# Second message pass of a four-layer graph network: sums kept in PSUM, message as a maximum, and the column numbers read from PSUM

## The chip, the cores and the metric

The kernel runs on one core of one Trainium2 chip. The metric is device time in microseconds of one launch, the median of several.

## The reference

3125 nodes of 256 features pass through four graph layers over 53125 edges, sorted by destination. The change acts on the first two. Each adds its result to `x`.

```python
def _L0_gnn_ref(node_in, edge_attr, edge_len_emb, ...):       # layer 0
    ...
    messages = msg_ang * msg_rad                               # four products per edge, weighted
    agg = jax.ops.segment_sum(messages, edge_dst, num_segments=node_in.shape[0])
    return agg / np.float32(np.sqrt(NUM_NEIGHBORS))

def _L1_gnn_ref(x, W1, b1, W2, b2, nn_index, k):               # layer 1, the second pass
    src = nn_index[0]
    tgt = nn_index[1]
    x_i = x[tgt]
    x_j = x[src]
    feat = jnp.concatenate([x_i, x_j - x_i], axis=-1)
    h = jax.nn.relu(feat @ W1 + b1)
    msg = h @ W2 + b2
    out = jax.ops.segment_sum(msg, tgt, num_segments=num_nodes)
    deg = jax.ops.segment_sum(jnp.ones((msg.shape[0], 1), dtype=msg.dtype), tgt, num_segments=num_nodes)
    return out / (deg + 1e-08)
...
h = jnp.maximum(_layernorm(x, axis=-1), 0.0)
x = x + _L1_gnn_ref(h, L1_gnn_W1, L1_gnn_b1, L1_gnn_W2, L1_gnn_b2, edge_index, 16)
```

## The kernel before

Nodes lie in 25 windows of 128 (one node to a partition), edges in 440 tiles of 128, each tile within one window. Per layer a node stage computes rows of all nodes into a table in DRAM, and an edge pass gathers the source row of each edge with an indirect DMA that GpSimd issues, then sums them by destination with a product by a one-hot matrix (edge by local destination). In the first pass (layer 0) VectorE makes four weighted one-hots per tile in one instruction and the sums stay in four PSUM slots, which ScalarE fills and empties per window. In the second pass (layer 1) the node part `v` of the destination is kept as three bf16 parts V0, V1, V2 and spread to the edges by three products with the turned one-hot; TensorE turns it, ScalarE copies it out, VectorE adds the gathered row `u`, ScalarE applies relu, TensorE multiplies with the one-hot into a PSUM bank, and VectorE adds that bank to `acc` in SBUF. Each engine runs a loop of eight tiles per iteration there, while the first pass is unrolled. Before it (`n1`) the parts and the table are made, behind it (`p1`) `acc` is turned and multiplied with W2.

Of the kernel before, what the change touches and what calls it, by code (L numbers as in the profile page):

```python
# [25 lines left out]
P = 128  # L26
# [4 lines left out]
U = 8  # L31
# [120 lines left out]
def gnn_kernel(nc, x, src, dst, attr10, attr4, ew, w00, w11, w01, w10, fc1, fc2, W1, b1, W2, b2,  # L152
               gW, att_s, att_d, gbias, ggam, gbet, eps3, w1, b31, g1, be1, w2, b32, g2, be2, out):
    with ExitStack() as ctx:
# [10 lines left out]
        tab2 = nc.dram_tensor("tab2", (N, D + HEADS), F32, kind="Internal").ap()  # L165
        x_d = nc.dram_tensor("x_d", (N, D), F32, kind="Internal").ap()
# [26 lines left out]
        iota_i = sb("iota_i", [P, P], I32)  # L193
        ones = sb("ones", [P, P])
# [130 lines left out]
        with nc.Block() as block:  # L325
# [30 lines left out]
            @block.gpsimd  # L356
            def _(pool):
                pool.iota(iota_i[:, :], [[1, P]], base=0, channel_multiplier=0).then_inc(s_p, 1)
                pool.iota(tile_i, [[1, NT]], base=0, channel_multiplier=0).then_inc(s_p, 1)
                pool.memset(ident[:, :], 0.0).then_inc(s_p, 1)  # L360
                pool.wait_ge(s_p, 3)
                pool.affine_select(out=ident[:, :], in_=ident[:, :], compare_op=ALU.not_equal, fill=1.0,
                                   base=0, pattern=[[-1, P]], channel_multiplier=1).then_inc(s_p, 1)

            @block.vector
            def _(dve):
# [45 lines left out]
                dve.wait_ge(s_p, 4)  # L412
                dve.tensor_copy(iota_n[:, :], iota_i[:, :])
                ch.link(dve.tensor_copy(tile_f, tile_i))
# [301 lines left out]
        s_xd = sem("x_parked")  # L716
        s_idx = sem("sources_as_indices")
# [23 lines left out]
        def in_slot(pe, s_begun, w):  # L741
            pe.wait_ge(s_begun, (w & 31) + 1)
            return bass.ds(w & (SLOTS - 1), 1)

        def zero_slots(s_zeroed):
# [4 lines left out]
        def windows_in_slots(act, s_zeroed, s_products, s_begun, s_kept, begin, keep):  # L750
            act.wait_ge(s_zeroed, SLOTS)
            for w in range(SLOTS):
                begin(w, w).then_inc(s_begun, 1)
            for a in range(0, NW, 5):
                last = nc.values_load_multi_w_load_instructions(ends[0:1, a:a + 5], engines=ACT_ONLY, min_val=1, max_val=NT)[1]
                for w in range(a, a + 5):
                    act.wait_ge(s_products, last[w - a] if w < NW - 1 else NT)
                    keep(w, w % SLOTS).then_inc(s_kept, 1)
                    if w + SLOTS < NW:
                        act.wait_ge(s_kept, w + 1)  # L760
# [5 lines left out]
        def weight(n):  # L766
# [5 lines left out]
        s_zeroed, s_rec, s_dl, s_ohb, s_oh, s_mm, s_begun, s_kept = sems(  # L772
            "e0", "zeroed", "records", "local", "onehot", "weighted_onehots", "products", "window_begun", "window_kept")
# [8 lines left out]
        with nc.Block() as block:  # L782
# [16 lines left out]
            def _(dve):  # L799
                def prepare(m):  # L800
# [7 lines left out]
                    dve.tensor_tensor(ohb[:, b:b + 4, :], iota_n[:, :].rearrange("p (a n) -> p a n", a=1).to_broadcast([P, 4, P]),  # L808
                                      rec[:, m:m + 4, DST:DST + 1].to_broadcast([P, 4, P]), ALU.is_equal).then_inc(s_ohb, 1)

                prepare(0)
# [10 lines left out]
            def _(pe):  # L822
                mm = nc.tensor.matmul
                zero_slots(s_zeroed)
                for n in range(NT):
# [7 lines left out]
                    bank = one(ps[:, in_slot(pe, s_begun, ws[u]), :])  # L833
# [9 lines left out]
            def _(act):  # L843
# [11 lines left out]
                windows_in_slots(act, s_zeroed, s_mm, s_begun, s_kept, begin, keep)  # L855
# [12 lines left out]
        vt = ring[:, 5:7, :]  # L868
        rdeg = sb("rdeg", [P, NW])
# [12 lines left out]
        s_st = [s_st, sem("n1_stored_1")]  # L882
        with nc.Block() as block:
            @block.sync
            def _(sp):
# [4 lines left out]
                sp.dma_start(x_d[(NW - 1) * P:N, :], xs[0:LAST, NW - 1, :]).then_inc(s_xd, 16)  # L890
                def step(w, u, i):
# [5 lines left out]
                sp.wait_ge(s_w, 48)  # L897
# [3 lines left out]
            def _(dve):  # L901
                norm_stats(dve, nm, xs)
                dve.wait_ge(s_w, 48)
# [15 lines left out]
                def rest(w, u):  # L919
                    dve.wait_ge(s_v0, w + 1)  # L920
                    dve.tensor_tensor(vt[:, u, :], vt[:, u, :], one(V0[:, bass.ds(w, 1), :]), ALU.subtract).then_inc(s_r, 1)

                def third(w, u):
                    dve.wait_ge(s_v1, w + 1)
                    dve.wait_ge(s_xd, 32)
                    dve.tensor_tensor(one(V2[:, bass.ds(w, 1), :]), vt[:, u, :], one(V1[:, bass.ds(w, 1), :]),
                                      ALU.subtract).then_inc(s_v2, 1)
# [20 lines left out]
            def _(act):  # L948
# [6 lines left out]
                def first_part(w, u):  # L955
                    act.wait_ge(s_vk, w + 1)
                    act.activation(one(V0[:, bass.ds(w, 1), :]), vt[:, u, :], ACT.Copy).then_inc(s_v0, 1)

                def second_part(w, u):
                    act.wait_ge(s_r, w + 1)  # L960
                    act.activation(one(V1[:, bass.ds(w, 1), :]), vt[:, u, :], ACT.Copy).then_inc(s_v1, 1)
# [17 lines left out]
            @block.gpsimd  # L979
            def _(pool):  # L980
                accumulate_clear(pool, s_clr, HID, 1)

            @block.tensor
            def _(pe):
                pe.wait_ge(s_wd, 1)
# [23 lines left out]
        s_oh, s_t, s_tk, s_x, s_za, s_z, s_q, s_acc = sems(  # L1009
            "e1", "onehot", "turned", "turned_kept", "expanded", "hidden_sum", "hidden",  # L1010
            "products", "added")
        hidden_rows = [buf[:, k, 0:HID] for buf in (turned, stage) for k in range(2)]
        oht1 = ohk[:, :, 0, :].bitcast(BF16)[:, :, 0:P]
        g0 = in_deep
        with nc.Block() as block:
# [3 lines left out]

            @block.scalar  # L1020
            def _(act):
                def relu(m, u):
                    act.wait_ge(s_za, m + 1)
                    z = hidden_rows[u % 4]
                    act.activation(z, z, ACT.Relu).then_inc(s_z, 1)  # L1025
                def step(n, u, it):
                    act.wait_ge(s_t, n + 1)
                    wait_at_least(act, s_x, n - 1)
                    act.activation(oht1[:, u % 2, :], ps[:, u % 2, 0:P], ACT.Copy).then_inc(s_tk, 1)  # L1029
                    if lagged(n, 1):  # L1030
                        relu(n - 1, (u - 1) % U)
                over_tiles(act, step)
                relu(NT - 1, U - 1)

            @block.vector
            def _(dve):
                state = {}
                def hidden(m, u, it):
                    dve.wait_ge(s_x, m + 1)
                    dve.wait_ge(s_g[u], g0[u] + 16 + it * 16)  # L1040
                    wait_at_least(dve, s_q, m - 3)
                    dve.tensor_tensor(hidden_rows[u % 4], ps[:, 2 + u % 2, :], ring[:, u, :], ALU.add).then_inc(s_za, 1)  # L1042
                def add(m, u):
                    dve.wait_ge(s_q, m + 1)
                    wait_at_least(dve, s_acc, m)
                    a = one(acc[:, bass.ds(state["w"][(u + 5) % U], 1), 0:HID])
                    dve.tensor_tensor(a, a, ps[:, 4 + u % 4, :], ALU.add).then_inc(s_acc, 1)  # L1047
                def step(n, u, it):
                    if u == 0:
                        state["w"] = window_values(DVE_ONLY, n, 5)  # L1050
                    wait_at_least(dve, s_q, n + 1 - U)
                    dve.tensor_scalar(oh[:, u, :], iota_n[:, :], local(n), None, ALU.is_equal).then_inc(s_oh, 1)
                    if lagged(n, 2):
                        hidden(n - 2, (u - 2) % U, it if u > 1 else it - 1)
                    if lagged(n, 5):
                        add(n - 5, (u - 5) % U)
                over_tiles(dve, step)
                hidden(NT - 2, U - 2, NT // U - 1)
                hidden(NT - 1, U - 1, NT // U - 1)
                state["w"] = window_values(DVE_ONLY, NT, 5)  # L1060
                for k in (5, 4, 3, 2, 1):
                    add(NT - k, U - k)

            @block.tensor
            def _(pe):
                state = {}
                def products(m, u):
                    pe.wait_ge(s_z, m + 1)
                    wait_at_least(pe, s_acc, m - 3)
                    nc.tensor.matmul(ps[:, 4 + u % 4, :], oh[:, u, :], hidden_rows[u % 4],  # L1070
                                     start=True, stop=True).then_inc(s_q, 1)
                def step(n, u, it):
                    if u == 0:
                        state["w"] = window_values(PE_ONLY, n, 0)
                    pe.wait_ge(s_oh, n + 1)
                    wait_at_least(pe, s_tk, n - 1)
                    nc.tensor.transpose(ps[:, u % 2, 0:P], oh[:, u, :], ident[:, :]).then_inc(s_t, 1)
                    if lagged(n, 3):
                        products(n - 3, (u - 3) % U)
                    pe.wait_ge(s_tk, n + 1)  # L1080
                    wait_at_least(pe, s_za, n - 1)
                    for k, part in enumerate((V0, V1, V2)):
                        last = nc.tensor.matmul(ps[:, 2 + u % 2, :], oht1[:, u % 2, :], one(part[:, bass.ds(state["w"][u], 1), :]),  # L1083
                                                start=(k == 0), stop=(k == 2))
                    last.then_inc(s_x, 1)
                over_tiles(pe, step)
                for k in (3, 2, 1):
                    products(NT - k, U - k)
# [4 lines left out]
        s_cp, s_tp, s_tk, s_mm, s_t1, s_x = sems("p1", "sums_kept", "turned", "turned_kept", "products", "biased", "added")  # L1093
        with nc.Block() as block:
            @block.sync
            def _(sp):
# [5 lines left out]
                sp.wait_ge(s_w, 64)  # L1102
# [828 lines left out]
```

## Time and profile before

| what | value |
|---|---|
| time, median of 3 | 3555.81 us (3550.78 to 3557.89) |
| profiled execution | 3552.73 us, span 3550.6 us, mean granted clock 0.815 |
| first pass | about 203 to 808 us of the span |
| node stage before the second pass | about 808 to 945 us |
| second pass | about 947 to 1708 us |
| behind it | about 1710 to 1775 us |
| the rest: layers 2 and 3 | to the end |
| busy share of the whole span | PE 83%, DVE 69%, ACT 34%, POOL 49% |

PE is TensorE, PEld its weight loads, DVE VectorE, ACT ScalarE, POOL GpSimd. L1042 is line 1042 of the kernel before. "Idle before" is the idle time of that engine just ahead of the instructions, with what ended it; "issue" means that nothing in the profile ended it. PEclk is the granted TensorE clock as a share of the full 2.4 GHz.

### The profile page before, as it was taken

What the parts mean: (1) busy time and instruction counts of PE and PEld (TensorE: products, weight loads), DVE (VectorE), ACT (ScalarE), POOL (GpSimd) and SP (SyncE); (2) the same over time, 40 slices, a digit from 0 to 9 for tenths busy, and PEclk for the clock granted to TensorE, in tenths of its full rate; (3) what the DMA queues carried; (4) which work ended last, traced back from release to release, by engine and by line L of the source; (5) the groups of instructions that cost most, each with busy time, mean ns of one, the idle gap of its engine ahead of it and who ended that gap; (6) DMA issues with size and microseconds to landing.
All of it is one profiled execution on the core that took longest, in us unless ns stands there. A gap on an engine that the chain in (4) does not pass through costs nothing. (4 is left out here: it accounts for less than half of the span.)

```text
span 3550.6 us, 63826 instructions
## 1 busy us (share of the span) xinstructions
PE 2939.7 (83%) x12283; PEld 1928.4 (54%) x12341; DVE 2456.3 (69%) x6308; ACT 1219.2 (34%) x3766; POOL 1756.0 (49%) x1770
## 2 busy tenths in 40 slices
PE   4779999997899999999958999888996188887875
PEld 2568888883344444444646777767774033333334
DVE  6756666665588888888758888888888633323247
ACT  3500000003455555555335555666553300000015
POOL 0057777771255555555035454555451077777700
PEclk9889999998999999999977666777665566657578
DMA  3157777773355555555222222222221133333321
GB/s 111 57 154 198 196 196 195 199 187 107 101 152 153 150 152 150 153 151 147 62 80 71 66 69 66 70 71 69 67 67 23 60 105 104 105 105 105 103 26 36
DMA packets 208916, 394.09 MB, mean 111 GB/s; under 512 B 94487, under 2 KB 116169, under 8 KB 208679
## 3 DMA queue, kind: packets, MB, share of 16 engines
q0 software_dynamic: 112640, 347.94, 35.1%
q1 hardware_dynamic: 95234, 44.58, 4.5%
q8 instruction: 57, 0.93, 0.1%
q14 instruction: 55, 0.45, 0.0%
q10 hardware_dynamic: 930, 0.18, 0.0%
HBM read 365.15 MB, written 27.40 MB: 111 GB/s over the span
## 5 line engine op out<-in xcount | busy, mean ns | idle before, releaser
L726 POOL DMA_INDIRECT edges<-tab,edges x880 | 833.7, 947 | 739.5 <-DVE stage L1042 207.0
L726 POOL DMA_INDIRECT acc<-tab,edges x440 | 465.8, 1059 | 330.3 <-DVE edges L802 196.8
L1723 PE MATMUL ps<-edges,oh 128*128 128x256 f32 x880 | 458.3, 636 | 101.3 <-DMA edges<-tab,edges 34.6
L814 DVE SCALAR_TENSOR_TENSOR big<-iota_n,edges 128x512 f32<-128x512 f32 x440 | 329.5, 751 | 176.0 <-PE ps L839 171.6
L1709 DVE TENSOR_SCALAR oh<-iota_n,edges 128x128 f32<-128x128 f32 x440 | 165.2, 377 | 397.2 <-PE ps L1723 383.6
L1723 PEld LDWEIGHTS ps<-edges,oh 128*128 128x128 f32 x880 | 203.4, 281 | 356.4 <-issue 354.7
L837 PEld LDWEIGHTS ps<-acc,big 128*128 128x128 f32 x2640 | 366.3, 192 | 23.1
L837 PE MATMUL ps<-acc,big 128*128 128x128 f32 x2640 | 367.7, 276 | 0.0
L835 PE MATMUL ps<-acc,big 128*128 128x256 f32 x880 | 303.0, 426 | 55.7 <-DMA acc<-tab,edges 17.9
L1047 DVE TENSOR_TENSOR acc<-acc,ps 128x512 f32 x440 | 298.3, 678 | 2.2 <-PE ps L1070 1.4
L1520 PEld LDWEIGHTS ps<-stage,big 128*128 128x128 f32 x880 | 213.7, 322 | 88.9 <-ACT stage L1361 64.8
L1083 PE MATMUL ps<-big,ohk 128*128 x825 | 251.0, 380 | 4.6 <-ACT ohk L1029 1.8
L1319 POOL DMA_INDIRECT edges<-tab,edges x152 | 152.4, 1003 | 186.0 <-PE ps L1515 130.7
L1400 DVE TENSOR_TENSOR acc<-tmp,ps 128x264 f32 x440 | 188.0, 427 | 74.4 <-PE ps L1515 57.3
L1070 PE MATMUL ps<-turned,oh 128*128 128x512 f32 x440 | 230.4, 605 | 0.0
L1520 PE MATMUL ps<-stage,big 128*128 128x16 f32 x880 | 192.0, 349 | 43.5 <-ACT stage L1361 43.5
L1070 PE MATMUL ps<-stage,oh 128*128 128x512 f32 x440 | 225.3, 594 | 1.2 <-DVE acc L1047 1.2
L1083 PEld LDWEIGHTS ps<-big,ohk 128*128 128x128 bf16 x880 | 85.1, 97 | 253.2 <-issue 250.8
L1319 POOL DMA_INDIRECT acc<-tab,edges x144 | 144.3, 1002 | 138.0 <-PE ps L1515 128.8
L851 ACT ACTIVATE xs<-ps 128x192 f32<-128x192 f32 x25 | 8.3, 331 | 589.6 <-PE ps L839 568.0
L1319 POOL DMA_INDIRECT big<-tab,edges x144 | 142.1, 987 | 135.4 <-PE ps L1515 123.4
L1025 ACT ACTIVATE stage<-stage 128x512 f32<-128x512 f32 x220 | 138.7, 630 | 170.6 <-DVE stage L1042 170.6
(287 smaller groups left out, 5683.3 us busy)
## 6 DMA issues: line engine op xcount, KB each, us to landing
edges<-tab,edges POOLq DMA_INDIRECT x1032
tab<-edges SPq DMA_DIRECT2D x48, 256.0 KB, 2.0
acc<-tab,edges POOLq DMA_INDIRECT x584
edges<-rec_d SPq DMA_DIRECT2D x440, 4.0 KB
tab<-big SPq DMA_DIRECT2D x24, 132.0 KB
x_d<-xs SPq DMA_DIRECT2D x1, 3072.0 KB
tab<-big SPq DMA_DIRECT2D x3, 1024.0 KB
xs<-in_x SPq DMA_DIRECT2D x4, 640.0 KB
```

Of the source, the lines that this page charges most:

```text
L726: pool.indirect_dma_start(rows_at[:, u, 0:width], None, table, bass.IndirectOffsetOnAxis(reci[:, n, SRC:SRC + 1], 0)).then_inc(s_g[u], 16)
L814: dve.scalar_tensor_tensor(ohc[:, n % KD, :, :], iota_n[:, :].rearrange("p (a n) -> p a n", a=1).to_broadcast([P, 4, P]), rec[:, n, DST:DS ...
L835: mm(to, k[:, 0, :], rows8[:, 1:8:2, :], start=False, stop=True, skip_group_check=True)
L837: mm(to[:, m:4:3 - m, :], k[:, 1 + m, :], rows8[:, 0:3 + 2 * m:2 + 2 * m, :], start=False, stop=True, skip_group_check=True)
L1047: dve.tensor_tensor(a, a, ps[:, 4 + u % 4, :], ALU.add).then_inc(s_acc, 1)
L1070: nc.tensor.matmul(ps[:, 4 + u % 4, :], oh[:, u, :], hidden_rows[u % 4], start=True, stop=True).then_inc(s_q, 1)
L1083: last = nc.tensor.matmul(ps[:, 2 + u % 2, :], oht1[:, u % 2, :], one(part[:, bass.ds(state["w"][u], 1), :]), start=(k == 0), stop=(k == 2))
L1319: pool.indirect_dma_start(ring2[b][:, u, :], None, tab2, bass.IndirectOffsetOnAxis(reci[:, n, SRC:SRC + 1], 0)).then_inc(s_g2[b], 16)
L1400: dve.tensor_tensor(a, tmp[:, :], ps[:, 6 + u % 2, 0:GQ], ALU.add).then_inc(s_acc, 1)
L1520: last = nc.tensor.matmul(ps[:, 4, 16 * u:16 * u + 16], oh2[b][:, u, :], fl[:, 16 * u:16 * u + 16], start=True, stop=True)
L1709: dve.tensor_scalar(oh[:, u, :], iota_n[:, :], local(n), weight(n), ALU.is_equal, ALU.mult).then_inc(s_oh, 1)
L1723: nc.tensor.matmul(one(ps[:, at, 0:D]), oh[:, u, :], ring[:, u, 0:D], start=False, stop=True, skip_group_check=True).then_inc(s_q, 1)
```

## The change

In the second pass the sums stay in the four PSUM slots, as in the first one. Each slot begins as degree times `v`, from `acc`, which the node stage now fills. Because relu(u + v) = max(u, -v) + v, the parts are stored with their signs turned, VectorE takes the maximum of `-v` and `u` in one instruction, and relu, the add to `acc` and the clearing of `acc` go. The turned one-hots are no longer made by TensorE and ScalarE: the destinations are written to DRAM as a bf16 list, read back spread over all partitions (eight tiles to a transfer) and compared with the partition number, 1024 columns to an instruction. Plain one-hots are made for four tiles at a time. The pass is unrolled. In both passes the row of column numbers that one-hots are compared with is read from a PSUM bank. In the stage behind, TensorE turns `acc` directly and ScalarE takes the copy that VectorE made.

```diff
+        iota_ps = ps[:, 7, 0:P]
+        iota_four = iota_ps.rearrange("p (a n) -> p a n", a=1).to_broadcast([P, 4, P])
...
# first pass, VectorE (4 tiles of plain one-hots, and the weighted ones of one tile)
-                    dve.tensor_tensor(ohb[:, b:b + 4, :], iota_n[:, :].rearrange("p (a n) -> p a n", a=1).to_broadcast([P, 4, P]),
+                    dve.tensor_tensor(ohb[:, b:b + 4, :], iota_four,
                                       rec[:, m:m + 4, DST:DST + 1].to_broadcast([P, 4, P]), ALU.is_equal).then_inc(s_ohb, 1)
...
+                dve.tensor_copy(iota_ps, iota_n[:, :]).then_inc(s_iota, 1)
...
-                    dve.scalar_tensor_tensor(ohc[:, n % KD, :, :], iota_n[:, :].rearrange("p (a n) -> p a n", a=1).to_broadcast([P, 4, P]),
+                    dve.scalar_tensor_tensor(ohc[:, n % KD, :, :], iota_four,
...
# node stage
+                sp.dma_start(dl_d.rearrange("(t q) e -> q t e", q=QT), dstT.rearrange("q (t e) -> q t e", t=4)).then_inc(s_w, 16)
...
-                    act.activation(one(V0[:, bass.ds(w, 1), :]), vt[:, u, :], ACT.Copy).then_inc(s_v0, 1)
+                    act.activation(one(acc[:, bass.ds(w, 1), :]), vt[:, u, :], ACT.Copy, scale=deg[:, bass.ds(w, 1)])
+                    act.activation(one(V0[:, bass.ds(w, 1), :]), vt[:, u, :], ACT.Copy, scale=-1.0).then_inc(s_v0, 1)
...
-                accumulate_clear(pool, s_clr, HID, 1)
...
# second pass, the new form
+        XB = 3
...
+            def _(sp):
+                for k in range(NT // U):
+                    wait_at_least(sp, s_oht, k - 1)
+                    sp.dma_start(dlb[:, k % 2, :], dl_d[U * k:U * (k + 1), :].rearrange("(o t) e -> o (t e)", o=1)
+                                 .to_broadcast([P, U * P])).then_inc(s_dlb[k % 2], 16)
...
+                def begin(w, k):
+                    return act.activation(ps[:, k, :], acc[:, w, :], ACT.Copy)
+
+                def keep(w, k):
+                    return act.activation(acc[:, w, :], ps[:, k, :], ACT.Copy)
+                windows_in_slots(act, s_q, 1, begin, keep)
...
+                def turned_one_hots(k):
+                    dve.wait_ge(s_dlb[k % 2], 16 * (k // 2 + 1))
+                    wait_at_least(dve, s_x, U * (k - 1))
+                    dve.tensor_scalar(oht1[:, k % 2, :], dlb[:, k % 2, :], iota_p[:, :], None, ALU.is_equal).then_inc(s_oht, 1)
+
+                def one_hots(m):
+                    wait_at_least(dve, s_q, m + 4 - U)
+                    dve.tensor_tensor(oh[:, m % U:m % U + 4, :], iota_four,
+                                      rec[:, m:m + 4, DST:DST + 1].to_broadcast([P, 4, P]), ALU.is_equal).then_inc(s_oh, 1)
...
+                for n in range(NT):
+                    dve.wait_ge(s_x, n + 1)
+                    dve.wait_ge(s_g[n % U], g0[n % U] + 16 + n // U * 16)
+                    wait_at_least(dve, s_q, n - 3)
+                    dve.tensor_tensor(hidden_rows[n % 4], ps[:, SLOTS + n % XB, :], ring[:, n % U, :], ALU.max).then_inc(s_za, 1)
+                    if n % 4 == 2 and n + 2 < NT:
+                        one_hots(n + 2)
+                    if n % U == 3 and n + 5 < NT:
+                        turned_one_hots((n + 5) // U)
...
+                def expand(n):
+                    if n % U == 0:
+                        ws.update(enumerate(windows_of_tiles(n), n))
+                        pe.wait_ge(s_oht, n // U + 1)
+                    wait_at_least(pe, s_za, n + 1 - XB)
+                    b = n // U % 2
                     for k, part in enumerate((V0, V1, V2)):
+                        last = nc.tensor.matmul(ps[:, SLOTS + n % XB, :], oht1[:, b, P * (n % U):P * (n % U + 1)],
+                                                one(part[:, bass.ds(ws[n], 1), :]), start=(k == 0), stop=(k == 2))
                     last.then_inc(s_x, 1)
...
+                def products(m):
+                    pe.wait_ge(s_za, m + 1)
+                    if m % 4 == 0:
+                        pe.wait_ge(s_oh, m // 4 + 1)
+                    nc.tensor.matmul(one(ps[:, in_slot(pe, ws[m], 1), :]), oh[:, m % U, :], hidden_rows[m % 4],
+                                     start=False, stop=True, skip_group_check=True).then_inc(s_q, 1)
+                for n in range(NT + 2):
+                    if n < NT:
+                        expand(n)
+                    if n >= 2:
+                        products(n - 2)
...
# stage behind
-                        last = nc.tensor.transpose(ps[:, u, P * t:P * (t + 1)], stage[:, u, P * t:P * (t + 1)], ident[:, :])
+                        last = nc.tensor.transpose(ps[:, u, P * t:P * (t + 1)], acc[:, w, P * t:P * (t + 1)], ident[:, :])
```

## Rows read from the trace of the kernel before

**Rows 1.** Windows: busy us (x instructions) of each engine, PEclk, DMA share, GB/s
```profile
280.00:780.00 500.00, 464.19 (x3292) 420.27 (x3291) 344.29 (x639) 20.95 (x117) 388.33 (x366) 1.00 0.73 196
...
960.00:1640.00 680.00, 649.97 (x2306) 287.58 (x2356) 577.49 (x1179) 350.79 (x786) 371.65 (x394) 1.00 0.53 152
```
**Rows 2.** Timeline, second pass: start us, busy us, what [idle before]
```profile
1149.87 1.02 PE L1070 MATMUL ps<-stage,oh 128*128 128x512 f32 x2
...
1151.38 0.27 PE L1077 MATMUL ps<-ident,oh 128*128 128x128 f32 x1
...
1151.49 1.02 PE L1070 MATMUL ps<-turned,oh 128*128 128x512 f32 x2
...
1153.72 0.32 PE L1077 MATMUL ps<-ident,oh 128*128 128x128 f32 x1 [0.56 <-issue]
```
**Rows 3.** Groups of the first pass, 300 to 800 us: busy, mean ns | idle before
```profile
L726 POOL DMA_INDIRECT acc<-tab,edges x365 | 387.5, 1062 | 111.7 <-issue 101.8 <-PE ps L839 9.1 <-DVE edges L802 0.7
...
L814 DVE SCALAR_TENSOR_TENSOR big<-iota_n,edges 128x512 f32<-128x512 f32 x364 | 272.7, 751 | 146.6 <-PE ps L839 143.2 <-issue 0.9
```

More of the change, by code:

```diff
@@ L165, in gnn_kernel @@
         tab2 = nc.dram_tensor("tab2", (N, D + HEADS), F32, kind="Internal").ap()
+        dl_d = nc.dram_tensor("dl_d", (NT, P), BF16, kind="Internal").ap()
         x_d = nc.dram_tensor("x_d", (N, D), F32, kind="Internal").ap()
@@ L193, in gnn_kernel @@
         iota_i = sb("iota_i", [P, P], I32)
+        iota_p = sb("iota_p", [P, 1])
         ones = sb("ones", [P, P])
@@ L363, in _ @@
                                    base=0, pattern=[[-1, P]], channel_multiplier=1).then_inc(s_p, 1)
+                pool.iota(idx[:, 0:1], [[1, 1]], base=0, channel_multiplier=1).then_inc(s_p, 1)
             @block.vector
@@ L411, in _ @@
                 dve.tensor_scalar(wB[MUL:P, 7 * MUL:8 * MUL], w11raw[MUL:P, :], INV_SQRT3, None, ALU.mult).then_inc(s_wl, 1)
-                dve.wait_ge(s_p, 4)
+                dve.wait_ge(s_p, 5)
                 dve.tensor_copy(iota_n[:, :], iota_i[:, :])
+                dve.tensor_copy(iota_p[:, :], idx[:, 0:1])
                 ch.link(dve.tensor_copy(tile_f, tile_i))
@@ L716, in gnn_kernel @@
         s_xd = sem("x_parked")
+        s_iota = sem("iota_in_psum")
+        iota_ps = ps[:, 7, 0:P]
+        iota_four = iota_ps.rearrange("p (a n) -> p a n", a=1).to_broadcast([P, 4, P])
         s_idx = sem("sources_as_indices")
@@ L739, in windows_of_tiles, with in_slot, zero_slots @@
             return nc.values_load_multi_w_load_instructions(win[0:1, bass.ds(n + U, U)], engines=PE_ONLY)[1]
-        def in_slot(pe, s_begun, w):
-            pe.wait_ge(s_begun, (w & 31) + 1)
+        s_zeroed, s_begun, s_kept = sems("window", "slots_zeroed", "begun", "kept")
+        def in_slot(pe, w, layer):
+            pe.wait_ge(s_begun, (w & 31) + (1 + layer * NW))
             return bass.ds(w & (SLOTS - 1), 1)
-        def zero_slots(s_zeroed):
+        def zero_slots():
             for k in range(SLOTS):
@@ L748, in zero_slots, with windows_in_slots @@
                                  start=True, stop=True).then_inc(s_zeroed, 1)
-        def windows_in_slots(act, s_zeroed, s_products, s_begun, s_kept, begin, keep):
-            act.wait_ge(s_zeroed, SLOTS)
+        def windows_in_slots(act, s_products, layer, begin, keep):
+            act.wait_ge(s_zeroed, SLOTS * (layer + 1))
             for w in range(SLOTS):
@@ L759, in windows_in_slots @@
                     if w + SLOTS < NW:
-                        act.wait_ge(s_kept, w + 1)
+                        act.wait_ge(s_kept, layer * NW + w + 1)
                         begin(w + SLOTS, w % SLOTS).then_inc(s_begun, 1)
@@ L767, in weight @@
             return one(rec[:, bass.ds(n, 1), EWT:EWT + 1])
-        s_zeroed, s_rec, s_dl, s_ohb, s_oh, s_mm, s_begun, s_kept = sems(
-            "e0", "zeroed", "records", "local", "onehot", "weighted_onehots", "products", "window_begun", "window_kept")
+        s_rec, s_dl, s_ohb, s_oh, s_mm = sems(
+            "e0", "records", "local", "onehot", "weighted_onehots", "products")
         deg = sb("deg", [P, NW])
@@ L823, in _ @@
                 mm = nc.tensor.matmul
-                zero_slots(s_zeroed)
+                zero_slots()
                 for n in range(NT):
@@ L832, in _ @@
                     pe.wait_ge(s_g[n % RD], 16 + n // RD * 16)
-                    bank = one(ps[:, in_slot(pe, s_begun, ws[u]), :])
+                    bank = one(ps[:, in_slot(pe, ws[u], 0), :])
                     k, to, rows8 = ohc[:, n % KD], by_block(bank[:, 0:D], 4), by_block(deep[:, n % RD, :], 8)
@@ L854, in keep @@
                     return act.activation(deg[:, w:w + 1], ps[:, k, D:D + 1], ACT.Copy)
-                windows_in_slots(act, s_zeroed, s_mm, s_begun, s_kept, begin, keep)
+                windows_in_slots(act, s_mm, 0, begin, keep)
         W1r = wbig[:, 0:4 * HID].rearrange("p (k f) -> p k f", k=4)
@@ L868, in gnn_kernel @@
         vt = ring[:, 5:7, :]
+        QT = NT // 4
+        dstT = oh[0:QT, 0:2, :].bitcast(BF16).rearrange("p a n -> p (a n)")
         rdeg = sb("rdeg", [P, NW])
@@ L882, in gnn_kernel @@
         s_st = [s_st, sem("n1_stored_1")]
+        s_dt, s_dtk = sems("n1", "destinations_turned", "destinations_kept")
         with nc.Block() as block:
@@ L890, in _ @@
                 sp.dma_start(x_d[(NW - 1) * P:N, :], xs[0:LAST, NW - 1, :]).then_inc(s_xd, 16)
+                sp.wait_ge(s_dtk, 1)
+                sp.dma_start(dl_d.rearrange("(t q) e -> q t e", q=QT), dstT.rearrange("q (t e) -> q t e", t=4)).then_inc(s_w, 16)
                 def step(w, u, i):
@@ L896, in _ @@
                 sp.wait_ge(s_st[1], 16 * (NW // 2))
-                sp.wait_ge(s_w, 48)
+                sp.wait_ge(s_w, 64)
                 sp.wait_ge(s_xd, 32)
@@ L901, in _ @@
             def _(dve):
+                dve.wait_ge(s_dt, 1)
+                dve.tensor_copy(dstT, ps[0:QT, 6, :]).then_inc(s_dtk, 1)
                 norm_stats(dve, nm, xs)
-                dve.wait_ge(s_w, 48)
+                dve.wait_ge(s_w, 64)
                 dve.tensor_tensor(Wd, W1r[:, 0:2, :], W1r[:, 2:4, :], ALU.subtract).then_inc(s_wd, 1)
@@ L920, in rest @@
                     dve.wait_ge(s_v0, w + 1)
-                    dve.tensor_tensor(vt[:, u, :], vt[:, u, :], one(V0[:, bass.ds(w, 1), :]), ALU.subtract).then_inc(s_r, 1)
+                    dve.tensor_tensor(vt[:, u, :], vt[:, u, :], one(V0[:, bass.ds(w, 1), :]), ALU.add).then_inc(s_r, 1)
                 def third(w, u):
@@ L925, in third @@
                     dve.wait_ge(s_xd, 32)
-                    dve.tensor_tensor(one(V2[:, bass.ds(w, 1), :]), vt[:, u, :], one(V1[:, bass.ds(w, 1), :]),
-                                      ALU.subtract).then_inc(s_v2, 1)
+                    dve.scalar_tensor_tensor(one(V2[:, bass.ds(w, 1), :]), vt[:, u, :], -1.0, one(V1[:, bass.ds(w, 1), :]),
+                                             ALU.mult, ALU.subtract).then_inc(s_v2, 1)
                 def step(w, u, i):
@@ L956, in first_part @@
                     act.wait_ge(s_vk, w + 1)
-                    act.activation(one(V0[:, bass.ds(w, 1), :]), vt[:, u, :], ACT.Copy).then_inc(s_v0, 1)
+                    act.activation(one(acc[:, bass.ds(w, 1), :]), vt[:, u, :], ACT.Copy, scale=deg[:, bass.ds(w, 1)])
+                    act.activation(one(V0[:, bass.ds(w, 1), :]), vt[:, u, :], ACT.Copy, scale=-1.0).then_inc(s_v0, 1)
                 def second_part(w, u):
                     act.wait_ge(s_r, w + 1)
-                    act.activation(one(V1[:, bass.ds(w, 1), :]), vt[:, u, :], ACT.Copy).then_inc(s_v1, 1)
+                    act.activation(one(V1[:, bass.ds(w, 1), :]), vt[:, u, :], ACT.Copy, scale=-1.0).then_inc(s_v1, 1)
                 def step(w, u, i):
@@ L977, in _ @@
                     parts(w, w % 2, w // 2)
-            @block.gpsimd
-            def _(pool):
-                accumulate_clear(pool, s_clr, HID, 1)
             @block.tensor
             def _(pe):
+                for t in range(4):
+                    last = nc.tensor.transpose(ps[0:QT, 6, P * t:P * (t + 1)], rec[:, QT * t:QT * (t + 1), DST], ident[:, :])
+                last.then_inc(s_dt, 1)
                 pe.wait_ge(s_wd, 1)
@@ L1003, in _ @@
                 over_windows_in_two(pe, turn, products)
-        s_oh, s_t, s_tk, s_x, s_za, s_z, s_q, s_acc = sems(
-            "e1", "onehot", "turned", "turned_kept", "expanded", "hidden_sum", "hidden",
-            "products", "added")
+        s_dlb, s_oht, s_oh, s_x, s_za, s_q = sems(
+            "e1", "destinations", "turned_onehots", "onehots", "expanded", "hidden", "products")
         hidden_rows = [buf[:, k, 0:HID] for buf in (turned, stage) for k in range(2)]
-        oht1 = ohk[:, :, 0, :].bitcast(BF16)[:, :, 0:P]
+        dlb = wbig[:, 0:2 * U * P // 2].bitcast(BF16).rearrange("p (b n) -> p b n", b=2)
+        oht1 = wbig[:, U * P:2 * U * P].bitcast(BF16).rearrange("p (b n) -> p b n", b=2)
         g0 = in_deep
+        XB = 3
+        s_dlb = [s_dlb, sem("e1_destinations_1")]
         with nc.Block() as block:
@@ L1018, in _ @@
                 gather_rows(pool, tab1, ring, U, HID, s_za, g0)
+            @block.sync
+            def _(sp):
[3 more added lines that the diff above has]
+                                 .to_broadcast([P, U * P])).then_inc(s_dlb[k % 2], 16)
+                for b in range(2):
+                    sp.wait_ge(s_dlb[b], 16 * len(range(b, NT // U, 2)))
@@ L1032, in _ @@
-                over_tiles(act, step)
-                relu(NT - 1, U - 1)
+                def begin(w, k):
[3 more added lines that the diff above has]
+                windows_in_slots(act, s_q, 1, begin, keep)
             @block.vector
             def _(dve):
[L1037 to L1062, printed above, removed]
+                def turned_one_hots(k):
+                    dve.wait_ge(s_dlb[k % 2], 16 * (k // 2 + 1))
+                    wait_at_least(dve, s_x, U * (k - 1))
+                    dve.tensor_scalar(oht1[:, k % 2, :], dlb[:, k % 2, :], iota_p[:, :], None, ALU.is_equal).then_inc(s_oht, 1)
@@ new lines, in one_hots @@
+                def one_hots(m):
+                    wait_at_least(dve, s_q, m + 4 - U)
+                    dve.tensor_tensor(oh[:, m % U:m % U + 4, :], iota_four,
+                                      rec[:, m:m + 4, DST:DST + 1].to_broadcast([P, 4, P]), ALU.is_equal).then_inc(s_oh, 1)
+                dve.tensor_copy(iota_ps, iota_n[:, :]).then_inc(s_iota, 1)
+                dve.wait_ge(s_iota, 2)
+                turned_one_hots(0)
+                one_hots(0)
+                for n in range(NT):
[7 more added lines that the diff above has]
+                        turned_one_hots((n + 5) // U)
@@ L1064, in _ @@
             @block.tensor
             def _(pe):
[L1066 to L1081, printed above, removed]
+                zero_slots()
@@ L1082, in step @@
+                ws = {}
+                def expand(n):
[4 more added lines that the diff above has]
+                    b = n // U % 2
                     for k, part in enumerate((V0, V1, V2)):
-                        last = nc.tensor.matmul(ps[:, 2 + u % 2, :], oht1[:, u % 2, :], one(part[:, bass.ds(state["w"][u], 1), :]),
-                                                start=(k == 0), stop=(k == 2))
+                        last = nc.tensor.matmul(ps[:, SLOTS + n % XB, :], oht1[:, b, P * (n % U):P * (n % U + 1)],
+                                                one(part[:, bass.ds(ws[n], 1), :]), start=(k == 0), stop=(k == 2))
@@ L1085, in step @@
                     last.then_inc(s_x, 1)
[L1086 to L1093, printed above, removed]
+                def products(m):
[4 more added lines that the diff above has]
+                                     start=False, stop=True, skip_group_check=True).then_inc(s_q, 1)
@@ L1094, in gnn_kernel @@
+                for n in range(NT + 2):
[3 more added lines that the diff above has]
+                        products(n - 2)
+        s_tp, s_tk, s_mm, s_t1, s_x = sems("p1", "turned", "turned_kept", "products", "biased", "added")
         with nc.Block() as block:
@@ L1101, in _ @@
                 sp.dma_start(xs[0:LAST, NW - 1, :], x_d[(NW - 1) * P:N, :]).then_inc(s_xd, 16)
-                sp.wait_ge(s_w, 64)
+                sp.wait_ge(s_w, 80)
                 sp.wait_ge(s_xd, 80)
@@ L1106, in _, with turn, products @@
             def _(act):
-                def step(w, u, i):
-                    wait_at_least(act, s_tp, w - 1)
-                    act.activation(stage[:, u, 0:HID], one(acc[:, bass.ds(w, 1), 0:HID]), ACT.Copy).then_inc(s_cp, 1)
-                over_windows(act, step)
+                for w in range(NW):
+                    act.wait_ge(s_tp, w + 1)
+                    wait_at_least(act, s_mm, w - 1)
+                    act.activation(turned[:, w % 2, 0:HID], ps[:, w % 2, :], ACT.Copy).then_inc(s_tk, 1)
             @block.tensor
             def _(pe):
-                def turn(w, u, i):
-                    pe.wait_ge(s_cp, w + 1)
+                def turn(w, u):
                     wait_at_least(pe, s_tk, w - 1)
                     for t in range(4):
-                        last = nc.tensor.transpose(ps[:, u, P * t:P * (t + 1)], stage[:, u, P * t:P * (t + 1)], ident[:, :])
+                        last = nc.tensor.transpose(ps[:, u, P * t:P * (t + 1)], acc[:, w, P * t:P * (t + 1)], ident[:, :])
                     last.then_inc(s_tp, 1)
-                def products(w, u, i):
+                def products(w, u):
                     pe.wait_ge(s_tk, w + 1)
@@ L1127, in products @@
                     last.then_inc(s_mm, 1)
-                over_windows_in_two(pe, turn, products)
+                for w in range(NW):
+                    turn(w, w % 2)
+                    if w:
+                        products(w - 1, (w - 1) % 2)
+                products(NW - 1, (NW - 1) % 2)
             @block.vector
             def _(dve):
-                dve.wait_ge(s_w, 64)
-                def keep(w, u, i):
-                    dve.wait_ge(s_tp, w + 1)
-                    wait_at_least(dve, s_mm, w - 1)
-                    dve.tensor_copy(turned[:, u, 0:HID], ps[:, u, :]).then_inc(s_tk, 1)
+                dve.wait_ge(s_w, 80)
                 def add(w, u, i):
@@ L1152, in add @@
                     dve.bn_stats(one(st[:, bass.ds(w, 1), :]), xw).then_inc(s_bn, 1)
-                over_windows_in_two(dve, keep, add)
+                for w in range(NW):
+                    add(w, w % 2, w // 2)
         GA = D + 2 * HEADS
@@ L1182, in _ @@
                 combine(dve, nm, D)
-                dve.wait_ge(s_w, 112)
+                dve.wait_ge(s_w, 128)
                 ch = Chain(dve, s_ch_2)
@@ L1213, in _ @@
             def _(pool):
-                accumulate_clear(pool, s_clr, D + HEADS, 2)
+                accumulate_clear(pool, s_clr, D + HEADS, 1)
             @block.tensor
@@ L1602, in _ @@
                     sp.dma_start(row, bcast_row(src_, D)).then_inc(s_w, 16)
-                sp.wait_ge(s_w, 160)
+                sp.wait_ge(s_w, 176)
             @block.scalar
@@ L1627, in _ @@
                 ch.link(dve.tensor_tensor(heads(o2), heads(o2), per_head(den), ALU.mult))
-                dve.wait_ge(s_w, 160)
+                dve.wait_ge(s_w, 176)
                 ch.link(dve.tensor_tensor(o2, o2, over_w(gb), ALU.add))
@@ L1674, in _ @@
             def _(pe):
-                pe.wait_ge(s_w, 208)
+                pe.wait_ge(s_w, 224)
                 for g in range(2):
@@ L1693, in _ @@
                                    bias=nbias[:, bass.ds(w, 1)], scale=rstd[:, bass.ds(w, 1)]).then_inc(s_h, 1)
[L1698 removed]
+        s_oh, s_q = sems("e3", "onehot", "products")
         g0 = [k + 16 * (NT // U) for k in in_deep]
@@ L1721, in step @@
                     pe.wait_ge(s_g[u], g0[u] + 16 + it * 16)
-                    at = in_slot(pe, s_begun, state["w"][u])
+                    at = in_slot(pe, state["w"][u], 2)
                     nc.tensor.matmul(one(ps[:, at, 0:D]), oh[:, u, :], ring[:, u, 0:D],
                                      start=False, stop=True, skip_group_check=True).then_inc(s_q, 1)
-                zero_slots(s_zeroed)
+                zero_slots()
                 over_tiles(pe, step)
@@ L1734, in keep @@
                     return act.activation(acc[:, w, 0:D], ps[:, k, 0:D], ACT.Copy)
-                windows_in_slots(act, s_zeroed, s_q, s_begun, s_kept, begin, keep)
+                windows_in_slots(act, s_q, 2, begin, keep)
         y1 = acc[:, :, 0:HID]
@@ L1747, in _ @@
                     sp.dma_start(row, bcast_row(src_, HID)).then_inc(s_w, 16)
-                sp.wait_ge(s_w, 256)
+                sp.wait_ge(s_w, 272)
             @block.vector
@@ L1757, in biased @@
                     dve.bn_stats(st[:, bass.ds(w, 1), :].rearrange("p a f -> p (a f)"), yw).then_inc(s_bn, 1)
-                dve.wait_ge(s_w, 256)
+                dve.wait_ge(s_w, 272)
                 over_windows(dve, lambda w, u, i: biased(w, u))
@@ L1803, in _ @@
                     sp.dma_start(row, bcast_row(src_, D)).then_inc(s_w, 16)
-                sp.wait_ge(s_w, 304)
+                sp.wait_ge(s_w, 320)
             @block.scalar
@@ L1847, in step @@
                         biased(w - 3, 1 - u)
-                dve.wait_ge(s_w, 304)
+                dve.wait_ge(s_w, 320)
                 over_windows(dve, step)
```

12 lines of the change are left out of this document (1 added, 11 removed).

## The prediction

> In the second pass TensorE sets the pace. In 680 us it is busy for 650 us at full clock, VectorE for 577 us, and GpSimd issues 394 gathers [rows 1], so a tile takes 680/394 = 1.73 us and 440 tiles 760 us. Inside an iteration of the loop one tile starts 1.62 us after the other (1149.87 to 1151.49), of which the transpose takes 0.11 us (1151.38 to 1151.49); at the iteration's end the next product comes 0.8 us later than that, behind an idle gap of the issue kind [rows 2].
>
> The change takes the transpose away (1.51 us stay) and unrolls the loop; I leave 0.04 us a tile for loading window numbers. That makes 1.55 us, 440 x 0.18 = 79 us less. VectorE loses an add and keeps one 512-wide instruction per tile beside shared one-hots, near 1 us, so it doesn't bind. GpSimd needs about 0.94 us and a gap of 0.28 us per gather, below 1.55 too.
>
> In the first pass GpSimd is nearly the pace: its 365 gathers at 1062 ns fill 387.5 us and 101.8 of its idle 111.7 us are issue [rows 3], so 1.37 us a tile. TensorE needs 464/364 = 1.28 us [rows 1]. Gathers took 371.65/394, or 943 ns, in the second pass [rows 1], where VectorE reads one operand from PSUM. If the column numbers in PSUM shorten the gather in the same way, TensorE binds and up to 440 x 0.08 = 35 us go; I count 15. The stages around the pass exchange one ScalarE copy per window for others, and I give them 4 us of gain. Sum: 3556 - 79 - 15 - 4 = 3458 us.
>
> The strongest way to slower: the four-fold repeated read from PSUM runs at half rate, so the 751 ns of L814 [rows 3] become 1.3 us, VectorE needs 1.65 us a tile in the first pass, which adds 0.28 x 440 = 123 us and gives 3600 us.
>
> I predict 3458 us, between 3420 and 3492; faster 0.96, same 0.01, slower 0.03.

## The result, and the profile after

The new kernel takes 3415.93 us (median of 4, 3409.47 to 3417.99) against 3554.3 us before; the ratio is 0.9608, 95% interval 0.9591 to 0.9624. That is 138 us less, below the predicted range of 3420 to 3492 us.

From the first and last start of the products in the two profiled executions (spans 3550.6 and 3413.9 us), the stages are:

| stage | before, us | after, us | difference |
|---|---|---|---|
| to the first product of the first pass | 203.8 | 209.5 | +5.7 |
| first pass | 604.2 | 556.0 | -48.2 |
| node stage between | 138.0 | 153.7 | +15.7 |
| second pass (spreading products) | 761.0 | 662.0 | -99.0 |
| stage behind it, to the products of layer 2 | 86.1 | 74.7 | -11.4 |
| layers 2 and 3 | 1757.5 | 1758.0 | +0.5 |

The 5.7 us ahead of the first product stay open: every experiment below has 207.5 to 209.0 us there, whatever its edit.

The windows view of the new kernel, with the columns of [rows 1] (PE, PEld, DVE, ACT and POOL, then PEclk, DMA share and GB/s):

```profile
300.00:760.00 460.00, 447.17 (x3277) 417.72 (x3276) 342.00 (x635) 19.87 (x111) 343.69 (x364) 1.00 0.77 212
960.00:1500.00 540.00, 540.00 (x1795) 241.59 (x1794) 319.42 (x494) 23.97 (x40) 338.04 (x360) 1.00 0.65 197
```

GpSimd issues 364 gathers in 460 us, 1.26 us a tile (1.37 before), and 360 in 540 us, 1.50 us a tile (1.73 before). In the second pass TensorE is busy for the whole window, where [rows 1] had 650 of 680 us. VectorE fell from 577 of 680 us to 319 of 540 us.

The timeline of the second pass, to be set beside [rows 2]:

```profile
1101.03 1.02 PE L1104 MATMUL ps<-stage,oh 128*128 128x512 f32 x2
1101.23 0.69 DVE L1078 TENSOR_TENSOR turned<-ps,edges 128x512 f32<-128x512 f32 x1 [0.82 <-PE ps L1096]
...
1101.89 0.59 PE L1096 MATMUL ps<-big,acc 128*128 x2
...
1102.32 0.38 PE L1096 MATMUL ps<-xs,acc 128*128 x1
...
1102.54 1.02 PE L1104 MATMUL ps<-stage,oh 128*128 128x512 f32 x2
```

One product starts 1.51 us after the other (1101.03 to 1102.54). No transpose and no idle gap of TensorE is left, and it is VectorE that waits for TensorE. (L1104 is line 1104 of the new kernel.)

The groups of the first pass from 300 to 760 us, which answer to [rows 3]:

```profile
L733 POOL DMA_INDIRECT acc<-tab,edges x364 | 344.2, 946 | 112.3 <-issue 79.5 <-PE ps L850 31.9 <-DVE edges L811 0.9
...
L825 DVE SCALAR_TENSOR_TENSOR big<-ps,edges 128x512 f32<-128x512 f32 x365 | 272.6, 749 | 108.1 <-PE ps L850 100.0 <-issue 3.7
```

The gather fell from 1062 to 946 ns, though nothing in GpSimd's program changed. VectorE's own instruction stayed at 749 ns (751 before). GpSimd now waits 31.9 us for TensorE (L850), which was 9.1 us before, and TensorE is busy 447 of 460 us: it is now mostly TensorE that sets the pace of this pass.

### The profile page after: what moved, and what is told of

It is laid out like the page before. It is cut to its first block and busy times, and to the rows that moved or that the text cites. A ratio compares the mean times of both kernels' runs of the same rounds, so it can differ in the third digit from the quotient of the medians.

```text
span 3413.9 us, 60231 instructions
## 1 busy us (share of the span) xinstructions
PE 2872.8 (84%) x11908; PEld 1908.2 (56%) x11909; DVE 2183.5 (64%) x5572; ACT 867.1 (25%) x2961; POOL 1693.8 (50%) x1770
## 5 line engine op out<-in xcount | busy, mean ns | idle before, releaser
L733 POOL DMA_INDIRECT acc<-tab,edges x440 | 416.1, 946 | 337.3 <-DVE edges L811 204.0
L1744 PE MATMUL ps<-edges,oh 128*128 128x256 f32 x880 | 477.0, 661 | 82.8 <-issue 34.3
L825 DVE SCALAR_TENSOR_TENSOR big<-ps,edges 128x512 f32<-128x512 f32 x440 | 328.4, 749 | 130.3 <-PE ps L850 121.3
L1744 PEld LDWEIGHTS ps<-edges,oh 128*128 128x128 f32 x880 | 211.2, 293 | 348.8 <-issue 347.7
L1096 PE MATMUL ps<-big,acc 128*128 x880 | 263.3, 381 | 2.3 <-DVE acc L1063 2.3
L1078 DVE TENSOR_TENSOR turned<-ps,edges 128x512 f32<-128x512 f32 x220 | 152.1, 691 | 158.2 <-PE ps L1096 158.2
L1096 PEld LDWEIGHTS ps<-big,acc 128*128 128x128 bf16 x880 | 86.2, 98 | 253.8 <-issue 253.7
L1104 PE MATMUL ps<-turned,oh 128*128 128x512 f32 x440 | 225.2, 593 | 0.0
L1078 DVE TENSOR_TENSOR stage<-ps,edges 128x512 f32<-128x512 f32 x220 | 152.1, 691 | 114.1 <-PE ps L1096 113.4
L1104 PE MATMUL ps<-stage,oh 128*128 128x512 f32 x440 | 224.6, 592 | 0.0
L1340 POOL DMA_INDIRECT acc<-tab,edges x144 | 144.7, 1005 | 138.0 <-PE ps L1536 125.4
L1408 DVE TENSOR_TENSOR tmp<-acc,rr 128x256 f32<-128x256 f32 x440 | 184.4, 419 | 13.8 <-issue 10.6
```

The source lines that it names most:

```text
L733: pool.indirect_dma_start(rows_at[:, u, 0:width], None, table, bass.IndirectOffsetOnAxis(reci[:, n, SRC:SRC + 1], 0)).then_inc(s_g[u], 16)
L825: dve.scalar_tensor_tensor(ohc[:, n % KD, :, :], iota_four, rec[:, n, DST:DST + 1], rec[:, n, COEF:COEF + 4].rearrange("p (c o) -> p c o", ...
L1078: dve.tensor_tensor(hidden_rows[n % 4], ps[:, SLOTS + n % XB, :], ring[:, n % U, :], ALU.max).then_inc(s_za, 1)
L1096: last = nc.tensor.matmul(ps[:, SLOTS + n % XB, :], oht1[:, b, P * (n % U):P * (n % U + 1)], one(part[:, bass.ds(ws[n], 1), :]), start=(k ...
L1104: nc.tensor.matmul(one(ps[:, in_slot(pe, ws[m], 1), :]), oh[:, m % U, :], hidden_rows[m % 4], start=False, stop=True, skip_group_check=Tru ...
L1340: pool.indirect_dma_start(ring2[b][:, u, :], None, tab2, bass.IndirectOffsetOnAxis(reci[:, n, SRC:SRC + 1], 0)).then_inc(s_g2[b], 16)
```

## Why a gather got shorter: the two traces

The one-line view of the gathers (duration min/median/max in ns), first before, then after:

```profile
L726 POOL DMA_INDIRECT acc<-tab,edges x440: 942/947/1476, 198.3 to 797.3; - x147
```

```profile
L733 POOL DMA_INDIRECT acc<-tab,edges x440: 940/946/1109, 204.4 to 754.8; - x147
```

The median never changed; a part of the gathers was much longer before. The timeline of the kernel before shows which:

```profile
501.58 0.95 POOL L726 DMA_INDIRECT acc<-tab,edges  x1 [0.30 <-issue]
...
501.95 0.69 DVE L808 TENSOR_TENSOR big<-iota_n,edges 128x512 bf16<-128x512 f32 x1
...
502.56 0.75 DVE L814 SCALAR_TENSOR_TENSOR big<-iota_n,edges 128x512 f32<-128x512 f32 x1
502.83 1.30 POOL L726 DMA_INDIRECT acc<-tab,edges  x1 [0.30 <-issue]
```

A gather that begins 0.27 us into a VectorE instruction with both inputs in SBUF takes 1.30 us. The one before it began 0.37 us ahead of such an instruction (L808) and takes 0.95 us. The whole pass shows the same: 165 of its 440 gathers took over 1.0 us, and each of them began while L814 or L808 was running; of the 167 that began outside these two, none took over 0.962 us. The extra time goes with what was left of the VectorE instruction when the gather began: with 0.4 to 0.5 us left the gather was 0.32 us longer (66 gathers), with 0.2 to 0.3 us left 0.12 us (23), with less than 0.1 us left it was not longer (83).

The Trainium skill, "SBUF — State Buffer", section "Who interferes with whom", says that a VectorE instruction with two SBUF inputs contends with a GpSimd instruction that reads SBUF, since its second input comes through a read interface the two share. The gather reads its row numbers from SBUF, and the trace agrees: 1.30 us against 0.95 us. The experiments test it.

## Experiments

**Column numbers in PSUM alone.** The kernel before, with only this:

```diff
-    dve.scalar_tensor_tensor(ohc[:, n % KD, :, :], iota_n[:, :].rearrange(...).to_broadcast([P, 4, P]),
+    dve.scalar_tensor_tensor(ohc[:, n % KD, :, :], iota_four,
...
-    dve.tensor_tensor(ohb[:, b:b + 4, :], iota_n[:, :].rearrange(...).to_broadcast([P, 4, P]),
+    dve.tensor_tensor(ohb[:, b:b + 4, :], iota_four,
...
+                dve.tensor_copy(iota_ps, iota_n[:, :]).then_inc(s_iota, 1)
```

> The kernel before, with the column numbers of the first pass read from PSUM and nothing else changed. Theory (VectorE instructions with two SBUF inputs hold up GpSimd's gathers, which set the pace of the first pass): the mean gather falls from 1062 ns to 946 ns, VectorE's own 751 ns stay within 5 ns, the first pass falls from 604 us to about 556 us, and the total by 45 to 50 us, to about 3506 us. Rival (the first pass got faster through something else in the new kernel, as the semaphores or the list of instructions): gather and total stay within 0.3% of before.

It took 3508.1 us against 3556.31 us, ratio 0.9868 (0.9838 to 0.9898), 48 us less. Its first pass takes 557.0 us, its second 761.0 us as before. In the windows view of 300 to 700 us GpSimd is busy 301.10 us for 319 gathers, 944 ns each:

```profile
300.00:700.00 400.00, 390.59 (x2872) 365.80 (x2871) 298.99 (x558) 18.86 (x105) 301.10 (x319) 1.00 0.79 214
```

The new kernel's first pass takes 556.0 us, so its whole gain comes from where the column numbers are read.

**Unrolling alone.** The kernel before, with only the second pass unrolled on TensorE, ScalarE and VectorE:

```diff
+def over_tiles_unrolled(eng, step):
+    for n in range(NT):
+        step(n, n % U, n // U)
...
-                over_tiles(pe, step)
+                over_tiles_unrolled(pe, step)
```

> The kernel before, with the second pass unrolled on its three engines and nothing else changed. Theory (TensorE's own work sets the pace, and the loop's end costs 0.8 us per eight tiles): the 0.8 us gaps go, a tile takes 1.62 to 1.64 us, the second pass falls from 765 us to about 720 us, the total by 38 to 48 us, to about 3511 us. Rival (VectorE, with 1.65 us of instructions per tile, sets the pace, and the gap at the loop's end is its lag made up): a tile stays at 1.70 us or more, the total falls by less than 12 us.

3530.95 us against 3556.31 us, ratio 0.9931 (0.9908 to 0.9954), 25 us less. The second pass fell by 34 us, to 727.0 us or 1.65 us a tile, between the two expectations. In the profiled execution the stages that the edit doesn't touch took 22 us more than before (5.2 us ahead of the first pass, 4.4 in it, 2.5 behind the second, 10.5 in layers 2 and 3), which is why the total fell by less; why they did stays open. The timeline of the pass shows why the gap did not go altogether:

```profile
1153.70 0.29 DVE L1057 TENSOR_SCALAR oh<-iota_n,edges 128x128 f32<-128x128 f32 x1 [0.82 <-issue]
...
1153.90 0.68 DVE L1047 TENSOR_TENSOR stage<-ps,edges 128x512 f32<-128x512 f32 x1
...
1154.75 0.30 PE L1082 MATMUL ps<-ident,oh 128*128 128x128 f32 x1 [0.18 <-issue]
```

Once in eight tiles both engines load window numbers, 0.59 us long on TensorE (PEldq) and 1.84 us on VectorE (DVEq):

```profile
L738 DVEq TENSOR_LOAD <-plan x39: 1840/1844/1857, 967.0 to 1468.4; - x39
L738 PEldq TENSOR_LOAD <-plan x39: 587/592/592, 969.2 to 1470.6; - x39
```

VectorE still stops 0.82 us there, but TensorE doesn't wait for it: at all 54 such places behind the first the one-hot that TensorE turns next was ready 0.40 us or more before the transpose. TensorE's own load ends 0.17 us before the transpose (median), so it is this load that makes TensorE late. The starts of the products lie 1.62 us apart at most tiles and 1.80 and 1.69 us at the two behind the load, 0.25 us more in eight tiles. The new kernel's TensorE makes the same load, and there no gap follows it:

```profile
L746 PEldq TENSOR_LOAD <-plan x45: 587/591/607, 965.5 to 1495.4; - x45
```

In the old order the load comes behind products that wait for ScalarE's copy of the turned one-hot; in the new one it ends 0.42 us (median) before TensorE's next product begins. That this order is the reason is read from the two traces, not run by itself.

**One more transpose per tile.** The new kernel, with

```diff
                     wait_at_least(pe, s_za, n + 1 - XB)
+                    nc.tensor.transpose(ps[:, SLOTS + n % XB, 0:P], ident[:, :], ident[:, :])
```

> The new kernel, with one more transpose of 128 by 128 f32 on TensorE per tile in the second pass, as the kernel before had, with nobody waiting for it (it turns the identity into a bank that the tile's own product then overwrites). Theory (TensorE's own time, back to back, is the pace): a tile goes from 1.50 to 1.61 us, the second pass up by 47 us, the total to 3463 us, give or take 8 us. Rival (the transposes cost through their chain TensorE to ScalarE to TensorE and not through their own time): less than 15 us.

3463.88 us, ratio to before 0.9746 (0.9715 to 0.9777), so 48 us more than the new kernel. The second pass takes 709.2 us against 662.0 us, 0.107 us a tile. Nobody waits for this transpose; what it costs is TensorE's own time.

**One more add of VectorE per tile, one input in PSUM.** The new kernel, with

```diff
...
+                    wait_at_least(dve, s_spare, n)
+                    dve.tensor_tensor(spare_out, spare_in, iota_four, ALU.add).then_inc(s_spare, 1)
```

> The new kernel, with one more 512-wide add of VectorE per tile in the second pass, one input in SBUF and one in PSUM, as long as the add that the change removed (its output is read by nobody). Theory (TensorE sets the pace of the new pass, and taking VectorE's add away gave no time by itself): busy time of VectorE rises by 0.6 us a tile to about 1.5 us, the tile stays at 1.50 to 1.53 us and the total within 12 us of the new kernel's 3416 us; gathers stay at 944 ns. Rival (taking work from VectorE is what gave the gain of the second pass): the tile goes back to 1.7 us, the total up by 85 us or more, to 3500 us.

The pass itself did as the theory expects and the total did not: it was to stay within 12 us of the new kernel's. The second pass takes 661.5 us (662.0 without the add):

```profile
960.00:1480.00 520.00, 518.15 (x1694) 232.68 (x1728) 494.07 (x822) 23.97 (x40) 326.52 (x346) 1.00 0.67 197
```

VectorE is now busy 494 of 520 us, 1.43 us a tile, and 346 tiles in 520 us are still 1.50 us each. Yet the kernel took 3477.12 us, ratio to before 0.9779 (0.9749 to 0.9809), 61 us more than the new kernel. All of it lies in layer 2, whose code no edit touches: from its node products to the first product of layer 3 it takes 1101.9 us against 1039.6 us. VectorE's waits from 1800 to 2500 us, first in the new kernel, then in this one:

```profile
DVE tmp L1408 <- issue: 9.3, 17, 0.6
```

```profile
DVE tmp L1412 <- issue: 41.3, 13, 3.4
```

And an instruction queue (packets, MB) from 1900 to 2400 us, in the same order:

```profile
q14 instruction: 2, 0.02, 0.0%
```

```profile
q14 instruction: 49, 0.40, 0.3%
```

VectorE stops 13 times for 3.1 to 3.4 us, about every 51 us, and in each of the 13 stops two packets of instructions begin, the first 0.3 to 0.6 us after the stop does. In 500 us 49 packets are fetched instead of 2. That pass is a loop; that the longer VectorE program ahead of it puts it elsewhere in the instruction stream is argued, not shown. The Trainium skill, "Runtime: NRT & Kernel Launch", section "Instruction fetch mechanics", says that a taken branch whose target lies outside the two pages at hand waits for a fetch. The trace agrees in kind (49 packets against 2); which page limits the loop crosses wasn't tried.

**The same add with both inputs in SBUF.**

```diff
-                    dve.tensor_tensor(spare_out, spare_in, iota_four, ALU.add).then_inc(s_spare, 1)
+                    dve.tensor_tensor(spare_out, spare_in, spare_in, ALU.add).then_inc(s_spare, 1)
```

> The same as the run with one more VectorE add per tile in the second pass, but both inputs of that add lie in SBUF (neither is the row of column numbers; nobody reads the output). Theory (any VectorE instruction with two SBUF inputs holds up a gather that GpSimd issues meanwhile): in the second pass the mean gather rises from 946 ns to between 1020 and 1200 ns, with single ones over 1.3 us, and, since a gather and its 0.3 us gap still fit into 1.50 us, the second pass stays within 12 us of 662 us. Rival (reading the column numbers from SBUF in the first pass was special, as a row read four times over, and two SBUF inputs as such do nothing): gathers stay at 943 to 950 ns.

3475.07 us, ratio to before 0.9777 (0.9761 to 0.9793), with the same fetches in layer 2. In the second pass, the gathers of the add with one PSUM input, then with two SBUF inputs, from 960 to 1480 us:

```profile
L733 POOL DMA_INDIRECT edges<-tab,edges x346: 941/947/959, 960.4 to 1480.0; - x173
```

```profile
L733 POOL DMA_INDIRECT edges<-tab,edges x346: 940/1145/1270, 959.2 to 1479.0; - x173
```

The median gather goes from 947 to 1145 ns, the mean to 1083 ns, by nothing but the place of one VectorE input. The longest is 1270 ns and not over 1300 as expected. The pass stays at 661.6 us, since GpSimd has time to spare there. So two SBUF inputs as such hold up a gather; the repeated row is nothing special.

**No seed in the node stage.** The new kernel without ScalarE's filling of the sums; GpSimd clears them, so degree times `v` is left out.

```diff
-                    act.activation(one(acc[:, bass.ds(w, 1), :]), vt[:, u, :], ACT.Copy, scale=deg[:, bass.ds(w, 1)])
...
+                accumulate_clear(pool, s_clr, HID, 1)
```

> The new kernel without ScalarE's instruction that fills the sums with degree times v in the node stage; GpSimd clears them to zero instead, as the kernel before did, so the term degree times v is left out of the result. Theory (the stage got longer because ScalarE, in order, now comes 0.5 us later to the rows that TensorE turns next, in each of the 25 windows, beside 4 us of waiting for the stored list): the time from the last product of the first pass to the first of the second falls from 154 us to between 139 and 145 us, and the total by 9 to 15 us, to about 3404 us. Rival (the stage is set by TensorE's products and the table's stores, and its extra 16 us come from the list's store and the unrolled code): less than 4 us.

3403.48 us, ratio to before 0.9573 (0.9557 to 0.9589), 12 us less than the new kernel. The node stage takes 141.9 us against 153.7 us, so the seed costs 12 of its extra 16 us. TensorE's waits for ScalarE's rows in that stage say how: 9.2 us before, 19.7 us in the new kernel, 8.7 us without the seed.

## Why the prediction was wrong

The direction and both mechanisms were right, the size was not: 3458 us was forecast, with 3420 to 3492 us as range, and 3416 us measured. The steps that failed are two terms of the sum: the shorter gathers of the first pass, counted at 15 us, gave 48, and the second pass, counted at 79 us, gave 99. The main cause of the measured 138 us is the second pass, 99 us shorter, because TensorE, which sets its pace, lost a transpose and its stops (1.73 us a tile became 1.50); the first pass, 48 us shorter because GpSimd's gathers are no longer held up (1062 ns became 946), is the second.

- **TensorE sets the pace of the second pass: right.** It is now busy 540 of 540 us at 1.50 us a tile, after 650 of 680 us at 1.73 us. With one transpose per tile put back, the kernel took 3463.88 us, 48 us more. With VectorE given one more 0.68 us add per tile, the pass stayed at 661.5 us (that kernel took 61 us more in all, and all of it in layer 2, where VectorE stops beside fetches of instructions).
- **Its size, 79 us: too small by 20.** The sum had 1.51 us of products, which is what the trace then shows, plus 0.04 us a tile, or 18 us, for loading window numbers. In the new kernel that charge doesn't exist: TensorE still makes the loads, and has no idle time left. The small rest is rounding: 662 us are 1.504 us a tile and not 1.51.
- **What makes up the 99 us.** Unrolling the old pass alone took 34 us off it (the kernel took 3530.95 us, 25 us less than before). The transpose is worth 47 us: the new pass takes 709.2 us with one per tile put back, 662.0 us without. Some 18 us are left. In the unrolled old pass TensorE still came 0.25 us late once in eight tiles, or 14 us in all, right behind its own load of window numbers; in the new pass no gap follows that load. That these stops are most of the 18 us is argued from the traces, not run by itself.
- **The prediction read the gap at the loop's end as a cost of the loop: right for the larger part.** Unrolling took 34 us. TensorE's load of window numbers, 0.59 us once in eight tiles, stays in the unrolled pass and still makes it late.
- **GpSimd as the pace of the first pass: right, and its size was the largest miss.** The forecast took 35 us as the most that a shorter gather could give, until TensorE binds, and counted 15, as if the effect were in doubt. Measured are 48 us, and the kernel before with the column numbers read from PSUM and nothing else took 3508.1 us, 48 us less than before. Two terms failed. The bound was too low: from 1.37 to 1.28 us a tile is 0.09 and not 0.08 us, or 40 us, and TensorE's 1.28 us, taken from its busy time before, was more than it needs; the new pass runs at 1.26 us a tile with TensorE busy for 1.23. TensorE does bind there, as forecast: it is busy 447 of 460 us, and GpSimd waits 31.9 us for it. And the discount was wrong, since the profile of before already decided it: gathers beside VectorE instructions with two SBUF inputs took 1062 ns (the first pass) and about 1000 ns (layer 2), and gathers beside instructions with one took 943 ns (the second pass). All 165 gathers of the first pass that took over 1.0 us began while a VectorE instruction with two SBUF inputs was running. And one more VectorE add per tile in the new second pass left the median gather at 947 ns with one input in PSUM, and made it 1145 ns with both in SBUF.
- **4 us of gain around the pass: wrong in sign for the node stage.** It got 15.7 us longer, and with the stage behind the pass the two took 4.3 us more. ScalarE runs in order, and the seed's 0.72 us per window come before the rows that TensorE turns next. Without the seed the stage took 141.9 us, 12 us less. VectorE also waits 3.1 us there for the stored list of destinations. The stage behind the pass gave 11.4 us, where TensorE now turns `acc` without the copy ahead of it; that this is what gave it wasn't run by itself.
- **The risk of a slower kernel, by reads of a repeated row from PSUM at half rate: did not happen.** The instruction takes 749 ns from PSUM and 751 ns from SBUF.

## What to carry to other kernels

Where GpSimd issues gathers on the path that sets the time, look at VectorE's instructions beside them: put one of two SBUF inputs into PSUM (here a constant row, at no cost to VectorE) and the gather's cadence returns. Look at single gathers and not at their median: it was 947 ns before and 946 after. In a pass where one engine is busy 95% of the time, sum that engine's own instruction starts at the steady place and expect the unrolled pass to run near that sum. Whether that engine's loads of register values cost anything depends on what stands ahead of them: behind a wait for another engine they cost 0.25 us in eight tiles here, without one nothing. But charge ScalarE for anything put ahead of work that TensorE waits for. When an edit lengthens an engine's program, compare the stages that it doesn't touch, above all loops, before reading the total.

## What the runs showed of the hardware that was not expected

- The place of one VectorE input alone, PSUM or SBUF, moved the median gather from 947 to 1145 ns. What counts is whether VectorE's instruction is already running when the gather begins: 0.27 us into one it took 1.30 us, 0.37 us ahead of one 0.95 us.
- Adding 440 VectorE instructions to the second pass cost nothing there and 62 us in a loop 100 us further on, where instruction packets in 500 us rose from 2 to 49 and VectorE stopped up to 3.4 us at a time. VectorE's stops of that kind in the whole of layer 2 add up to 51.1 us against 10.6 us, and its waits for TensorE to 75.9 us against 57.0 us.
- In the new second pass TensorE ran at full granted clock with no idle time for 540 us, and layers 2 and 3 behind it, at 0.5 to 0.8 of it, took as long as before (1758.0 against 1757.5 us).
